# Two-dimensional scans on eight cores: the difference product on four quarters of TensorE, transposes in pairs, and another order ahead of the first unit

## The edit

The eight matmuls of the differences of a unit stood as two halves of the heads, each a pair of masks and a pair of pieces, with a wait for ScalarE's exponential before each half. They now stand as four masks and four pieces, one for each quarter of the array, with one wait and one signal for all. For that the second half of the heads reads the pieces of the other direction's partitions: `crossed` is a copy of `cut` with its halves swapped, made by two DMAs a group, the spread takes four DMAs a group instead of two, and `unseen` has a second set of columns. The transposes of the two pairs of one chunk go into one bank and are copied out together, once in two units, and the scores have a bank of their own, in which they wait for the weighing of the unit before. ScalarE's instructions stand in another order: exponentials, cuts and copies ahead of its transfers. Ahead of the first unit, VectorE instead of ScalarE fills the first `spread`, the second fill no longer precedes the first transfers, `ds` is loaded earlier, and the loads of batches 1 and 2 wait for the first spread.

```diff
...
@@ -1271,15 +1271,18 @@
         GQ = GROUP * SIDE
         CUT_ROWS = PIECES * HEADS
         ROWS = CUT_ROWS + PIECES
+        HALF_CUT = CUT_ROWS // 2
+        SPREADS = 6
         spread = S.sb2("spread", [128, HEADS, GROUP, SIDE], dtype=BF16)
         cut = S.sb2("cut", [128, GROUP, SIDE], dtype=BF16)
         first_piece, second_piece, beyond_first = S.sb("first_piece", [128, GQ], BF16), S.sb("second_piece", [128, GQ], BF16), S.sb("beyond_first", [128, GQ])
-        own, unseen = (S.sb(n, [128, SIDE], BF16) for n in ("own", "unseen"))
+        own, unseen = S.sb("own", [128, SIDE], BF16), S.sb("unseen", [128, 2, SIDE], BF16)
+        crossed = S.sb2("crossed", [128, GROUP, SIDE], dtype=BF16)
         NE, E_AHEAD = 3, 2
         e = S.sb2("e", [128, HEADS, SIDE], NE)
         m_ = S.sb2("m", [128, HEADS, SIDE])
-        AHEAD = 4
-        bct = S.sb2("bct", [128, 2, 128], AHEAD)
+        AHEAD = 2
+        bct = S.sb2("bct", [128, 2, PAIRS, 128], AHEAD)
         ecum = S.sb2("ecum", [128, SUMS, GROUP, HEADS])
         y, first = ([S.sb2(f"{n}{P}", [128, 2, DI]) for P in range(PAIRS)] for n in ("y", "first"))
         ds, skip = S.sb("ds", [128, NDIR, DI]), S.sb2("skip", [128, DI])
...
@@ -1455,11 +1459,12 @@
             sp.wait_ge(rates_blank, 2)
             for P in range(PAIRS):
                 load_rates(P, 0)
+            sp.dma_start(ds[:], a["ds"][0].partition_broadcast(128)).then_inc(ds_in, 16)
             for P in range(PAIRS):
                 load(P, 0)
             for P in range(PAIRS):
                 load_rates(P, 1)
-            sp.dma_start(ds[:], a["ds"][0].partition_broadcast(128)).then_inc(ds_in, 16)
+            sp.wait_ge(spread_in[0], SPREAD_IN)
             for batch in range(1, NBUF - 1):
                 for P in range(PAIRS):
                     load(P, batch)
...
@@ -1543,13 +1548,13 @@
 
             for n in range(X_AHEAD):
                 step_in(n)
-            to_end(0)
             pool.wait_ge(ds_in, 16)
             for k in range(1, NDIR):
                 after(pool, d_sum, k - 1)
                 pool.tensor_tensor(ds[:, 0], ds[:, 0], ds[:, k], ALU.add).then_inc(d_sum, 1)
             pool.wait_ge(d_sum, NDIR - 1)
             skip_term(0)
+            to_end(0)
...
@@ -1565,13 +1570,15 @@
         @block.tensor
         def _(pe):
             QUARTERS = ((0, 0), (1, 1), (0, 1), (1, 0))
-
-            def turn(n):
-                P, c = unit(n)
-                wait_loaded(pe, n)
-
-                done(pe, m_ready, n - PAIRS)
-                pe.transpose(misc_ps[P][:, 0:128], buffer(bz, n).rearrange("p t n -> p (t n)"), ident[:]).then_inc(turned[P], 1)
+            ACROSS = ((0, 0), (0, 1), (1, 0), (1, 1))
+
+            def turn(c):
+
+                after(pe, bct_ready, c)
+                for P in range(PAIRS):
+                    wait_loaded(pe, c * PAIRS + P)
+                    ins = pe.transpose(turn_ps[:, P * 128:(P + 1) * 128], buffer(bz, c * PAIRS + P).rearrange("p t n -> p (t n)"), ident[:])
+                ins.then_inc(turned, 1)
...
@@ -1597,23 +1604,24 @@
                 if n == 0:
                     pe.wait_ge(masked, 2)
                 pe.wait_ge(cut_ready, g + 1)
-                pe.wait_ge(spread_in[g % 2], (g // 2 + 1) * 2 * 16)
-                for half in range(2):
-                    after(pe, e_ready, 2 * n + half - 1)
-                    hs = slice(half * HALF_HEADS, (half + 1) * HALF_HEADS)
-                    for d in range(2):
-                        not_seen = unseen[part(d)].unsqueeze(1).to_broadcast([HALF, HALF_HEADS, SIDE])
-                        pe.matmul(diff_ps[d * HALF:d * HALF + SIDE, half, 0:HALF_E], own[part(d)], not_seen, start=True, stop=False)
-                    for d in range(2):
-                        rows = slice(d * HALF, d * HALF + ROWS)
-                        ins = pe.matmul(diff_ps[d * HALF:d * HALF + SIDE, half, 0:HALF_E], cut[g % 2][rows, x], spread[g % 2][rows, hs, x], start=False, stop=True)
-                    ins.then_inc(differed, 1)
+                pe.wait_ge(spread_in[g % 2], (g // 2 + 1) * SPREADS * 16)
+                after(pe, e_ready, 2 * n)
+                for half, d in ACROSS:
+                    at = d ^ half
+                    not_seen = unseen[part(at), half].unsqueeze(1).to_broadcast([HALF, HALF_HEADS, SIDE])
+                    pe.matmul(diff_ps[d * HALF:d * HALF + SIDE, half, 0:HALF_E], own[part(at)], not_seen, start=True, stop=False)
+                for half, d in ACROSS:
+                    at = (d ^ half) * HALF
+                    rows, hs = slice(at, at + ROWS), slice(half * HALF_HEADS, (half + 1) * HALF_HEADS)
+                    ins = pe.matmul(diff_ps[d * HALF:d * HALF + SIDE, half, 0:HALF_E], (cut, crossed)[half][g % 2][rows, x], spread[g % 2][rows, hs, x], start=False, stop=True)
+                ins.then_inc(differed, 1)
 
             def scores(n):
                 P, c = unit(n)
-                done(pe, bct_ready, n)
+                pe.wait_ge(bct_ready, c + 1)
+                done(pe, m_ready, n - 1)
                 for d in range(2):
-                    ins = pe.matmul(misc_ps[P][part(d), G:G + SIDE], bct[n % AHEAD][part(d), d, part(d)], bct[n % AHEAD][part(d), 1 - d, d * HALF:d * HALF + SIDE], start=True, stop=True)
+                    ins = pe.matmul(score_ps[part(d), P * HALF:P * HALF + SIDE], bct[c % AHEAD][part(d), d, P, part(d)], bct[c % AHEAD][part(d), 1 - d, P, d * HALF:d * HALF + SIDE], start=True, stop=True)
                 ins.then_inc(g_ready[P], 1)
 
             def from_state(n):
...
@@ -1651,12 +1659,11 @@
             pe.wait_ge(blank, BLANKS)
             sums_along(0)
             turn(0)
-            turn(1)
             sums(0)
-            sums_along(1)
             for n in range(E_AHEAD):
                 differences(n)
             scores(0)
+            sums_along(1)
             for n in range(UNITS):
                 from_state(n)
                 to_state(n)
@@ -1668,8 +1675,8 @@
                     sums_along(n // GROUP + 2)
                 if n % GROUP == 2 and n // GROUP + 1 < NG:
                     sums(n // GROUP + 1)
-                if n + 2 < UNITS:
-                    turn(n + 2)
+                if n % PAIRS == 0 and n + PAIRS < UNITS:
+                    turn(n // PAIRS + 1)
                 within(n)
 
         @block.scalar
...
@@ -1684,7 +1691,10 @@
                 if g == 0:
                     act.wait_ge(blank, BLANKS)
                 act.wait_ge(rates_in[g % 2], (g // 2 + 1) * PAIRS * 2 * 16)
-                act.copy(copies[g % 2][:, :, 0:CUT_ROWS].rearrange("p x (r h) -> p x r h", r=PIECES), rates[g % 2][:].rearrange("p t j h -> p (t j) h").unsqueeze(2).to_broadcast([128, GROUP, PIECES, HEADS])).then_inc(copied, 1)
+                for half in range(2):
+                    rows, hs = slice(half * HALF_CUT, (half + 1) * HALF_CUT), slice(half * HALF_HEADS, (half + 1) * HALF_HEADS)
+                    mine = rates[g % 2][:].rearrange("p t j h -> p (t j) h")[:, :, hs].unsqueeze(2).to_broadcast([128, GROUP, PIECES, HALF_HEADS])
+                    act.copy(copies[g % 2][:, :, rows].rearrange("p x (r h) -> p x r h", r=PIECES), mine).then_inc(copied, 1)
 
             def cut_first(g):
...
@@ -1697,22 +1707,30 @@
                 after(act, cut_ready, g)
                 act.copy(second_piece[:], beyond_first[:]).then_inc(second_cut, 1)
 
-            def spread_pieces(g):
+            def spread_pieces(g, half):
 
                 act.wait_ge(cut_ready, g + 1)
-                act.wait_ge(patterned, 2)
-                after(act, differed, (g - 1) * GROUP * 2)
+                act.wait_ge(patterned, min(g + 1, 2))
+                after(act, differed, (g - 1) * GROUP)
                 for d in range(2):
-                    to = slice(d * HALF + CUT_ROWS, d * HALF + ROWS)
-                    act.dma_start(spread[g % 2][to], cut[g % 2][d * HALF:d * HALF + CUT_ROWS]).then_inc(spread_in[g % 2], 16)
-
-            def take_turned(n):
-                P, c = unit(n)
-                done(act, turned, n)
-                done(act, off_ready, n - AHEAD)
-                act.copy(bct[n % AHEAD][:, 0], misc_ps[P][:, 0:128])
-                act.copy(bct[n % AHEAD][part(0), 1], misc_ps[P][part(1), 0:128])
-                act.copy(bct[n % AHEAD][part(1), 1, part(1)], misc_ps[P][part(0), part(1)]).then_inc(bct_ready[P], 1)
+                    at = (d ^ half) * HALF
+                    hs = slice(half * HALF_HEADS, (half + 1) * HALF_HEADS)
+                    mine = slice(d * HALF + half * HALF_CUT, d * HALF + (half + 1) * HALF_CUT)
+                    act.dma_start(spread[g % 2][at + CUT_ROWS:at + ROWS, hs], cut[g % 2][mine]).then_inc(spread_in[g % 2], 16)
+
+            def cross_pieces(g):
+
+                for d in range(2):
+                    here, over = d * HALF, (1 - d) * HALF
```

(85 more changed lines are left out.)

## What the kernel has to compute

```python
def _ssd_chunk_scan(x, dt, A, Bs, Cs, R):
    ...
    dA = jnp.transpose(dtc, (0, 1, 3, 2)) * A[None, None, :, None]
    Acum = jnp.cumsum(dA, axis=-1)
    diff = Acum[..., :, None] - Acum[..., None, :]
    tri = jnp.tril(jnp.ones((CHUNK, CHUNK), bool))
    Lmat = jnp.where(tri, jnp.exp(diff), 0.0)
    xdt = xc * dtc[..., None]
    Y_diag = jnp.einsum('bcqhn,bcshn,bchqs,bcshp->bcqhp', Cc, Bc, Lmat, xdt)
    decay_last = jnp.exp(Acum[..., -1:] - Acum)
    states = jnp.einsum('bcqhn,bchq,bcqhp->bchpn', Bc, decay_last, xdt)
    chunk_decay = jnp.exp(Acum[..., -1])
    ...
    Y_off = jnp.einsum('bcqhn,bchpn,bchq->bcqhp', Cc, prev, jnp.exp(Acum))
    return (Y_diag + Y_off).reshape(Bsz, L, Hh, P)
```

## Where the time went without the edit

| | before |
|---|---|
| time, median of 3 runs | 1069.28 us (1066.01 to 1072.28) |
| the profiled execution's own time | 1069.03 us |
| its span on the slowest core (core 3) | 1067.2 us |
| spans of the eight cores | 1052.1 to 1067.2 us |
| mean granted TensorE clock of the cores | 0.924 to 0.933 |
| TensorE matmuls busy, of the span | 899.3 us (84%) |
| VectorE, ScalarE, GpSimd busy, of the span | 635.8, 511.4, 507.5 us |

### Profiler output for the unedited kernel

How to read it: one execution, slowest core, us unless ns; L and a number is a source line. 1 busy time by engine, 2 the same in 40 slices (tenths; PEclk the granted TensorE clock), 3 DMA queues, 4 the chain that set the end, 5 groups by cost and what they waited for, 6 DMA issues and landing times. The chain is left out here.

```text
span 1067.2 us, 31529 instructions; the slowest of 8 cores (1052.1 to 1067.2 us)
## 1 busy us (share of the span) xinstructions
PE 899.3 (84%) x12794; PEld 762.4 (71%) x12794; DVE 635.8 (60%) x1073; ACT 511.4 (48%) x1072; POOL 507.5 (48%) x543
## 2 busy tenths in 40 slices
PE   2199999689995996899985289999999999999197
PEld 1177777689995894578774168888788888888175
DVE  1622321011123662687998458888888888988495
ACT  2144444343444222577986345554445444543375
POOL 2310000000001303666451389999898999989350
PEclk9999999798997995899998579999999999999598
DMA  9366697788833000134365645566665766762772
GB/s 184 80 181 193 187 198 192 206 196 214 224 93 77 33 1 18 61 106 137 121 187 154 165 119 133 138 158 182 181 183 156 194 182 180 193 177 82 219 202 60
DMA packets 150678, 158.59 MB, mean 149 GB/s; under 512 B 72037, under 2 KB 144437, under 8 KB 148598
## 3 DMA queue, kind: packets, MB, share of 16 engines
q1 hardware_dynamic: 144998, 140.96, 49.6%
q10 hardware_dynamic: 5536, 15.61, 5.6%
HBM read 96.91 MB, written 65.25 MB: 152 GB/s over the span
## 5 line engine op out<-in xcount | busy, mean ns | idle before, releaser
L1730 ACT ACTIVATE sc_e<-sc_ps_diff 128x336 f32<-128x336 f32 x224 | 89.1, 449 | 162.2 <-PE sc_ps_diff L1609 161.9
L1647 PE MATMUL sc_ps_yd<-sc_xdt,sc_m 64*56 64x32 f32 x5376 | 161.6, 214 | 4.1 <-issue 3.5
L1647 PEld LDWEIGHTS sc_ps_yd<-sc_xdt,sc_m 64*56 64x56 f32 x5376 | 148.7, 128 | 19.2 <-issue 5.8
L105 POOL TENSOR_TENSOR mo_gl<-space,mo_gh 96x1344 fp32r<-96x1344 f32 x1 | 4.4, 4429 | 227.2 <-ACT mo_gh L698 227.2
L1517 POOL TENSOR_TENSOR sc_xdd<-sc_xdt,sc_ecum 128x384 f32<-128x384 f32 x112 | 106.1, 947 | 10.6 <-ACT sc_ecum L1722 7.8
L655 DVE TENSOR_TENSOR space<-tp_ps_tp,space 96x448 f32<-96x448 f32 x42 | 23.5, 613 | 134.2 <-PE tp_ps_tp L610 133.4
L1508 POOL TENSOR_TENSOR sc_xdt<-sc_u 128x384 f32<-128x384 f32 x112 | 99.8, 891 | 5.9 <-PE sc_ps_yd L1647 4.6
L645 ACT COPY tp_o<-tp_ps_op 56x896 f32<-56x896 f32 x36 | 59.4, 1650 | 85.5 <-PE tp_ps_op L600 85.5
L1799 DVE TENSOR_TENSOR sc_m<-sc_e,sc_ps_misc 128x672 f32<-128x672 f32 x112 | 94.1, 840 | 5.9 <-PE sc_ps_misc L1616 5.9
L1526 POOL TENSOR_TENSOR sc_kept<-sc_state,sc_ecum 128x384 f32<-128x384 f32 x112 | 93.8, 837 | 7.9 <-DVE sc_state L1814 7.9
L916 POOL TENSOR_TENSOR si_u<-si_u,si_part 128x448 f32<-128x448 f32 x56 | 66.4, 1185 | 47.9 <-ACT si_part L1001 42.4
(11 more groups left out here) (224 smaller groups left out, 2336.1 us busy)
## 6 DMA issues: line engine op xcount, KB each, us to landing
sc_u<-u SPq DMA_DIRECT2D x112, 178.5 KB
y<-sc_y SPq DMA_DIRECT2D x56, 168.0 KB
first<-sc_y SPq DMA_DIRECT2D x52, 168.0 KB
sc_first<-first SPq DMA_DIRECT2D x52, 168.0 KB
so_y<-y SPq DMA_DIRECT2D x22, 336.0 KB, 9.8
toeplitz<-tables SPq DMA_DIRECT2D x56, 126.0 KB
gated_w<-pr_xo SPq DMA_DIRECT2D x56, 126.0 KB
gated_h<-pr_xo SPq DMA_DIRECT2D x56, 126.0 KB
```

What stands on the lines that cost most here:

```text
L1647: ins = pe.matmul(yd_ps[half * HALF:half * HALF + SIDE, cols], m_[P][rows, h], xdt[n % NX][rows, cols], start=True, stop=True)
L1730: act.activation(e[n % NE][:, hs].rearrange("p h q -> p (h q)"), diff_ps[:, half, 0:HALF_E], ACT.Exp).then_inc(e_ready, 1)
```

## Expected

TensorE set the pace at a 3.28 us pitch; relieved, GpSimd would bound it at 3.02, taken as 3.12 us. 1069.3 less 18 us (scans) and 6 us (head) gave 1045 us, range 1033 to 1060 us.

## On the chip

New time over old: 1.0051, so slower.

| | before | after |
|---|---|---|
| median of 20 runs each | 1067.29 us (1063.8 to 1076.72) | 1074.02 us (1065.86 to 1097.92) |
| ratio | | 1.0051, 95% interval 1.0031 to 1.0071 |
| profiled execution, its time | 1069.03 us | 1065.86 us |
| spans of the eight cores in it | 1052.1 to 1067.2 us | 1046.9 to 1064.1 us |
| TensorE matmuls busy, slowest core | 899.3 us | 877.0 us |

The change makes the kernel slower by 0.5%, where 1045 us had been forecast. The ratio and its interval leave out the two longest runs of after (1087.39 and 1097.92 us), whose slowest cores were granted less of the clock, 0.90 and 0.85. The profiled execution of after is the shortest of its 20, so its trace flatters the kernel by some 8 us; what it shows of the waits is read with that in mind.

A forecast was written before the change was run, and what follows sets the result against it.

The forecast's parts named there:

- The array work: Difference product in the scans: eight matmuls in two steps instead of four, TensorE from 3.21 to 2.92 us a unit.
- the new pitch: Time per unit in the 112 units of the scans: 3.12 us instead of 3.28, 18 us less in all.
- the term for stalls: In the scans: 3.12 us a unit against GpSimd's 3.02, for jitter and the scores' wait; microsecond stalls more likely hidden.
- the scores' new wait: Scores in the scans wait for the previous weighing; counted with jitter in the 3.12 us a unit.
- TensorE's new slack: In the scans, TensorE at 2.92 us a unit under GpSimd's 3.02; a few stalls of a microsecond would hide there.
- The limit: In the scans GpSimd, untouched by the change, bounds the pitch next, at 3.02 us a unit.
- the strongest way to slower: Crossed pieces usable 9.3 us after issue, too late: 13 groups lose 6.5 us each, about 1130 us; slower overall 0.06.
- The head: Ahead of the first unit: spread transfers freed of a cast and later loads, against six transfers instead of two; 6 us gained.
- the pairing of the transposes: Transposes of two pairs copied out together: saves ScalarE, which idles half the time; no gain in time was counted.

## Afterwards

### Why the prediction was wrong

**The main cause.** The changed kernel was slower because TensorE, with less array work to do, stood still more often, above all while it was late on its instructions. TensorE's code comes in packets of 16 KB, about 250 records of matmuls and weight loads, one each 4.9 us. In the traces every stop of over 0.3 us between two matmuls of one source line, 36 before and 134 after on eight cores, ends 1.2 to 1.7 us after such a packet has landed. Before, TensorE was busy for 98.6% of 340 us in the scans and lost 3.7 us a core in this way; after, it lost 15.3 us, and with other waits it idled 27.8 us instead of 4.7. A run of the changed kernel gave TensorE the product within the chunk in half as many matmuls, in slightly more array time (every second head's weights left out, so the result is not whole). These stops fell to 2.7 us, and it took 1053.06 us (0.9837 of before) instead of 1074.02 us (1.0051). The same edit in the kernel before left it at 0.9991, where 0.05 us more of array time a unit ate up what fewer stops gave. That makes late instructions, with the clock that falls behind them, the cause of some 21 of the 29 us between forecast and outcome. With the difference product put back on two quarters the stops within one line were 8.6 us, and 7.0 us when the crossing transfers were left out too: more array work hides them in part.

**The array work fell as forecast.** I had 3.21 us of TensorE a unit less 0.29 us for the differences on four quarters. In 340 us of the scans TensorE was busy 335.3 us a core before and 311.0 after. With the time at the low clock counted half (2.6 and 14.9 us at 1.2 GHz) that is 334.0 against 303.5 us, for 104.0 and 103.6 units: 3.21 against 2.93 us a unit.

**The step that failed is the new pitch, and in it the term for stalls.** I took GpSimd's 3.02 us as the next limit and 3.12 us a unit with jitter and the scores' new wait, so 18 us less in all over 112 units, and wrote that a few stalls of a microsecond would hide in TensorE's new slack. They did not hide. Measured from the first to the last weighing it was 366.3 us for 111 steps, 3.30 us, against 3.26 before. The limit itself was well read: with half the instructions in that product, the last four groups of eight units ran at 3.06 us a unit. But over all 111 steps that kernel took 3.18 us, so the 0.10 us that I had added to GpSimd's time was too small by 7 us even with few stops. (GpSimd was also nearer than the 0.26 us that I gave: that is its distance from the pitch of 3.28 us, and from TensorE's busy 3.21 us it is 0.19.) What I left out is that TensorE, at 2.92 of 3.02 us, would have had only 0.10 us a unit to make up a delay in, and that work waiting in front of an engine is also what covers the delays of its own supply. Once the engine has caught up with that work, each late packet is seen in full. That such a queue is the link is argued from this pattern, not measured; the trace doesn't show how full the queue is. The Trainium skill, in "Runtime: NRT & Kernel Launch", section "Instruction fetch mechanics", has instruction memory refilled in 16 KiB blocks of 256 instructions, a cost "mostly hidden". The trace agrees on the size (16,384 bytes, about 250 records) and on "mostly hidden" for the kernel before, but after the change a stop followed 134 of some 570 blocks, and there the measurement decides. The Trainium skill, in "TensorE: Matmul & The Clock Gate", section "Architectural detail", gives TensorE a queue of 64 instructions; a full one would cover a short delay, and no run here shows its fill.

**The clock came on top.** After such stops the granted clock fell to its lower level: on core 1 a stop of 2.80 us at 864.7 us was followed by a stretch of 5 us at 0.50. Of the 20 stretches at 1.2 GHz that began between 630 and 970 us in the trace of the changed kernel, 19 began behind a stop within one line, of 0.8 to 2.8 us, and one behind two waits of 0.7 us. The time at 1.2 GHz grew from 2.6 to 14.9 us a core. At half speed 12.3 us more cost about 6 us of array time. It fell to 2.3 us where the product had half the instructions, so it is mostly a consequence. I had not counted with it, since the rows that I read said 1.00.

**The crossing transfers.** I had named as the strongest way to slower that the copies of the other direction's pieces come late, 6.5 us in each of 13 groups, since I took 9.3 us from their issue to their use. The kind was right and the size was wrong: in the case shown for core 6 it was 5.3 us (708.47 to 713.73 us), and the difference matmuls at the start of a group stopped for them by up to 1.2 us, 3.1 us a core in all. Sent one unit earlier, they no longer stopped these matmuls, but TensorE's idle time stayed at 28 us and the kernel at 1.0025 (0.9988 to 1.0062) of before. Yet they are not free. With the differences back on two quarters the kernel took 1.0080 with these transfers and 0.9967 without. In that kernel the transfers cost 12 us, about what the quarters gain at best, and more than the 0.5% by which the whole change is slower. How much of it the kernel with four quarters pays is not shown, as it can't do without them. So this cost and that of the late instructions are not parts of one sum.

**The head.** I took 6 us as its gain. From the first transfer of rates to the first weighing the time fell from 25.9 to 18.5 us in the mean of the cores, 7.4 us. But the first eight units then took 30.7 instead of 26.0 us, so 2.7 us are left. A part of this is work that only changed sides: the second group's sums along the rows now stand behind the first scores and not ahead of them, 1.6 us on core 0. Another is the clock: these eight units ran 9.1 us of their time at the low level instead of 2.2 us, which costs about 3.5 us. The two overlap, as these sums ran at the low level. The windows of core 0 show it, before (first weighing at 616.5 us) and after (at 613.2 us); the last three columns are clock, DMA share and GB/s:

```profile
615.00:620.00 5.00, 5.00 (x83) 3.93 (x82) 2.64 (x4) 2.71 (x8) 3.50 (x5) 0.67 0.47 124
620.00:625.00 5.00, 5.00 (x122) 4.11 (x119) 4.49 (x8) 2.34 (x9) 4.62 (x6) 1.00 0.01 3
```

```profile
615.00:620.00 5.00, 4.16 (x62) 2.88 (x60) 2.46 (x4) 2.31 (x7) 5.00 (x8) 0.50 0.85 234
620.00:625.00 5.00, 5.00 (x98) 4.66 (x98) 3.97 (x6) 0.92 (x3) 5.00 (x7) 0.50 0.61 147
625.00:630.00 5.00, 5.00 (x78) 4.14 (x72) 2.34 (x4) 1.63 (x5) 4.04 (x5) 0.65 0.51 117
```

With the new head, two quarters and no crossing transfers the first eight units took 28.6 us with only 2.8 us at the low level, so the clock is not all of it. No run took the head alone, so this part rests on the traces.

**What the pairing of the transposes did.** ScalarE's busy time in the scans fell (160.6 to 145.2 us of 320 on core 6), and it was not the limit. Together with the rest of the change but without quarters and crossing, the kernel was 0.3% faster than before.

**What stays open.** Why some blocks come later than others was not tried; the packets themselves took a median of 1.1 us before and after. So is what empties TensorE besides the late instructions. Of the 12.5 us of other idle time after the change, the product with the state waits 6.2 us a core for VectorE's state, the differences 3.2 us, nearly all for the crossing transfers, and the product within the chunk 2.3 us for VectorE to read its last result. The wait for the state need not be a loss: it was 8.2 us in the kernel with half the instructions, which was 21 us faster and had GpSimd busy for 305 of 320 us. Nor was it tried whether another spacing of the same instructions, with a whole result, brings their gain.

### What to carry to other kernels

Before taking array work from an engine that is over 95% busy, look for its short stops between instructions of one loop that waits for nothing, and for the instruction packets in front of them: these delays may be what the work was hiding, and here they grew fourfold as it went. Count instructions as a resource of their own; here 12 matmuls of 128 columns in place of 24 of 32, a test that left out a part of the result, were worth 2% in the kernel that had slack and nothing in the one that had none. When a saving needs new transfers, price it without the saving and with them: in the kernel with two quarters they cost the 1.1% that four quarters gave at best.

### What the runs showed of the hardware

TensorE can be late on its instructions in straight-line code: every one of 170 stops within one source line ended 1.21 to 1.72 us after the end of a 16 KB instruction packet (80% of them, in the changed kernel, between 1.32 and 1.59 us), and stops of up to 2.80 us occurred in the changed kernel. In that kernel 19 of 20 falls of the granted clock to its lower level came behind such a stop. The stops fell on the same places of the program on several cores at once: the stop within `sums_along` that is shown for core 1 at 864 us has its like, of 0.8 to 2.8 us, in the same loop on all eight cores. All four 64-row, 64-column quarters of the array run bf16 matmuls of 336 columns together, into two banks: 8 matmuls in two steps of 0.14 us at the full clock.
